# Later closing of a GELU chunk and one logarithm burst per scan chunk

### Which function is being tuned?

```
def _L1_ffn(x, ...):                    # GELU experts, E = 8, hidden 128..512 each
    h = x @ down_w + down_b             # 256 -> 128
    logits = x @ router_w + router_b - 1e-7 * cost
    topv, topi = top_k(softmax(logits), 2)
    gate = softmax(topv)
    for k in range(2):
        acc = sum over e of gelu(gelu(h * mask_e) @ w1_e + b1_e) @ w2_e + b2_e
        out = out + acc * gate[k]
    out = out + 0.1 * (gelu(gelu(h) @ shared_w1 + b1) @ shared_w2 + b2)
    return out @ up_w + up_b + gelu(x) @ core_w + core_b

def _L1_attn(x, ...):                   # selective scan, 16 states
    A = -exp(A_log)
    delta, B, C = split(x @ x_proj_w.T)
    delta = softplus(delta @ dt_proj_w.T + dt_proj_b)
    h[t] = exp(delta[t] * A) * h[t-1] + (delta * x)[t] * B[t]
    return sum over states of h * C + x * D
```

### What does the change do?

In the GELU stages the down product of a unit comes four units after its up product, where it was three, and the ring of hidden units has seven places for six. `mix`, `finish` and `add` of a chunk move to units 4, 5 and 9 of the next chunk, the tasks of the next chunk's routing move some units later, and the index search is taken out of `pick` as `hits`. The first two chunks stand ahead of the loop on VectorE and TensorE. In the scan stage both exponentials and then both logarithms of the softplus are done together at slots 25 and 26, and the tasks that prepare the next chunk are cut into smaller ones and move to other slots.

```diff
@@ -541,7 +541,8 @@
...
-        RING = 6
+        RING = 7
+        LAG = 4
...
+        def ring(u):
+
+            return u % RING
@@ -718,6 +719,9 @@
...
+
+            def hits(c):
+                base = c * STEPS + CHOOSE
                 for t in range(CT):
                     last = dve.max_index(top_at[:, t, :], top_p[:, t, :], probs[:, t, :])
                 last.then_inc(chain, 1)
@@ -780,23 +784,30 @@
...
-            def chunk(c, par, norm_ahead=True, last=False):
...
                 for u in range(3, UNITS):
                     hidden(c, par, u)
                     low(c, par, u - 1)
+                    if not first:
+                        if u == 4:
+                            mix(c - 1, 1 - par)
+                        if u == 9:
+                            add(c - 1)
                     if not last:
-                        if u == 6:
+                        if u == 7:
                             choose(c + 1)
-                        if u == 8:
+                        if u == 10:
                             pick(c + 1)
-                        if u == 9:
+                        if u == 11:
+                            hits(c + 1)
+                        if u == 12:
                             low_h(c + 1, 1 - par)
-                        if u == 10:
+                        if u == 13:
                             weigh(c + 1)
                     if norm_ahead:
-                        if u in range(13, 13 + CT):
-                            norm_stats(c + 2, u - 13)
-                        if u == 13 + CT:
+                        if u in range(14, 14 + CT):
+                            norm_stats(c + 2, u - 14)
+                        if u == 14 + CT:
                             norm_gather(c + 2)
...
                     low(c + 1, 1 - par, 0)
-                mix(c, par)
-                if not last:
                     hidden(c + 1, 1 - par, 2)
                     low(c + 1, 1 - par, 1)
-                add(c)
@@ -828,12 +837,16 @@
...
-            with dve.Fori(0, CHUNKS // 2 - 1) as pair:
+            chunk(0, 0, first=True)
+            chunk(1, 1)
+            with dve.Fori(1, CHUNKS // 2 - 1) as pair:
                 c = pair * 2
                 chunk(c, 0)
                 chunk(c + 1, 1)
             chunk(CHUNKS - 2, 0, norm_ahead=False)
             chunk(CHUNKS - 1, 1, norm_ahead=False, last=True)
+            mix(CHUNKS - 1, 1)
+            add(CHUNKS - 1)
@@ -929,15 +942,15 @@
...
-                        if u == 5:
+                        if u == 7:
                             core_in(c + 1, 1 - par)
-                        if u == 7:
-                            h_in(c + 1, 1 - par)
-                        if u == 8:
+                        if u == 9:
                             exps(c + 1)
                         if u == 10:
+                            h_in(c + 1, 1 - par)
+                        if u == 12:
                             tanhs(c + 1)
-                        if u == 13:
+                        if u == 15:
                             keep_gates(c + 1)
@@ -1048,31 +1061,32 @@
...
-            def chunk(c, par, last=False):
+            def chunk(c, par, first=False, last=False):
                 for u in range(3, UNITS):
                     up(c, par, u)
-                    down(c, par, u - 3)
+                    if u >= LAG:
+                        down(c, par, u - LAG)
+                    elif not first:
+                        down(c - 1, 1 - par, UNITS + u - LAG)
+                    if u == 5 and not first:
+                        finish(c - 1, 1 - par)
                     if not last:
                         if u == 3:
                             turn_half(c + 1, 0)
                         if u == 4:
                             turn_half(c + 1, 1)
-                        if u == 5:
+                        if u == 6:
                             route(c + 1)
-                        if u == 7:
+                        if u == 9:
                             h_out(c + 1)
-                        if u == 13:
+                        if u == 15:
                             turn_gates(c + 1)
-                if not last:
-                    up(c + 1, 1 - par, 0)
-                down(c, par, UNITS - 3)
-                if not last:
-                    up(c + 1, 1 - par, 1)
-                down(c, par, UNITS - 2)
-                down(c, par, UNITS - 1)
-                if not last:
-                    up(c + 1, 1 - par, 2)
-                finish(c, par)
+                for u in range(UNITS, UNITS + LAG - (0 if last else 1)):
+                    if not last:
+                        up(c + 1, 1 - par, u - UNITS)
+                    down(c, par, u - LAG)
+                if last:
+                    finish(c, par)
@@ -2052,9 +2068,9 @@
...
-                        if n == 2:
+                        if n == 1:
                             norm_stats(c + 1)
-                        if n == 7:
+                        if n == 8:
                             split_bc(c, par)
                         if n in (12, 13):
                             soft(c + 1, 1 - par, n - 12)
@@ -2107,8 +2123,8 @@
...
-                    if s in (25, 26) and not last:
-                        dus(c + 1, 1 - par, s - 25)
+                    if s in (27, 28) and not last:
+                        dus(c + 1, 1 - par, s - 27)
@@ -2148,12 +2164,16 @@
...
-            def logs(beside, m):
+            def exps(beside):
+                for m in range(KD):
+                    act.wait_ge(s_act, used_act(beside, DT0 + m))
+                    act.activation(z_exp[:, m, :], z_abs[:, m, :], ACT.Exp, scale=-1.0).then_inc(s_zexp, 1)
+
+            def logs(beside):
                 c = chunk_of(beside)
-                act.wait_ge(s_act, used_act(beside, DT0 + m))
-                act.activation(z_exp[:, m, :], z_abs[:, m, :], ACT.Exp, scale=-1.0).then_inc(s_zexp, 1)
-                act.wait_ge(s_zexp, 2 * c + m + 1)
-                act.activation(z_log[:, m, :], z_exp[:, m, :], ACT.Ln, bias=const["one"][:, 0:1]).then_inc(s_log, 1)
+                for m in range(KD):
+                    act.wait_ge(s_zexp, 2 * c + m + 1)
+                    act.activation(z_log[:, m, :], z_exp[:, m, :], ACT.Ln, bias=const["one"][:, 0:1]).then_inc(s_log, 1)
@@ -2172,19 +2192,19 @@
...
-                        if s == 8:
+                        if s == 10:
                             norm_apply(c + 1)
-                        if s == 11:
-                            keep(c, par, TA, xnT[:, 1 - par, 0, :])
-                            keep(c, par, TB, xnT[:, 1 - par, 1, :])
-                        if s == 14:
+                        if s in (15, 16):
+                            keep(c, par, TA + s - 15, xnT[:, 1 - par, s - 15, :])
+                        if s == 19:
                             keep(c, par, LOW, low[:, :])
-                        if s == 19:
-                            for m in range(KD):
-                                biased(c, par, m)
-                        if s in (20, 21):
-                            logs(c, s - 20)
-                        if s == 23:
+                        if s in (23, 24):
+                            biased(c, par, s - 23)
+                        if s == 25:
+                            exps(c)
+                        if s == 26:
+                            logs(c)
+                        if s == 27:
                             keep(c, par, BCT, bcT[:, 1 - par, :])
@@ -2208,27 +2228,30 @@
...
+            def turn_half(beside, at, k):
+                if k == 0:
+                    pe.wait_ge(s_xn, chunk_of(beside) + 1)
...
+                for t in range(CT):
+                    last = pe.transpose(bank(at, TA + k)[:, t * P:(t + 1) * P], xn[:, t, k * P:(k + 1) * P], const["ident"][:, :])
+                last.then_inc(s_fill, 1)
+
+            def project_low(beside, at, par):
                 pe.wait_ge(s_act, used_act(beside, TB))
                 for k in range(KD):
                     last = pe.matmul(bank(at, LOW)[0:RANK, :], w["low"][:, k, :], xnT[:, par, k, :], start=(k == 0), stop=(k == KD - 1))
                 last.then_inc(s_fill, 1)
...
+
+            def project_bc(at, par, ts):
+                for t in ts:
                     for k in range(KD):
...
+                if ts[-1] == CT - 1:
+                    last.then_inc(s_fill, 1)
@@ -2282,19 +2305,23 @@
...
-                        if s == 7:
-                            turn_halves(c, par)
-                        if s == 9:
-                            project(c, par, 1 - par)
-                        if s == 13:
+                        if s in (7, 8):
+                            turn_half(c, par, s - 7)
+                        if s == 12:
+                            project_low(c, par, 1 - par)
+                        if s in (13, 14):
```

(49 more changed lines are left out.)

### What did one profiled run look like?

The page is one execution under the profiler, slowest core; times in us unless marked ns, Lnnn a source line. Parts: engine busy times, 40 slices in busy tenths (PEclk is TensorE's granted clock), DMA queues, the critical chain, the costliest instruction groups (busy, mean ns, idle before and its releaser), DMA issues. The chain is left out here.

```text
span 3112.1 us, 45512 instructions
## 1 busy us (share of the span) xinstructions
PE 2627.9 (84%) x12888; PEld 1682.6 (54%) x12888; DVE 2094.2 (67%) x4272; ACT 1494.1 (48%) x2758; POOL 770.8 (25%) x734
## 2 busy tenths in 40 slices
PE   6999986898988997799996999967677777689987
PEld 5888853344444443688884666642232222366665
DVE  5666577667666673466554776758888888667765
ACT  3323222366666665232324565555555555365654
POOL 1000010122322333110001211116565666412110
PEclk9999988799999999799997999978888889799998
DMA  4211136122222220221110111100000000011102
GB/s 149 69 58 49 64 120 197 35 64 70 66 63 68 64 64 26 85 69 59 52 59 28 55 48 33 55 10 1 1 0 0 0 0 1 3 52 55 54 27 82
DMA packets 128293, 159.97 MB, mean 51 GB/s; under 512 B 20672, under 2 KB 83072, under 8 KB 127824
## 3 DMA queue, kind: packets, MB, share of 16 engines
q1 hardware_dynamic: 128176, 158.60, 17.1%
HBM read 131.91 MB, written 26.25 MB: 51 GB/s over the span
## 5 line engine op out<-in xcount | busy, mean ns | idle before, releaser
L1669 DVE TENSOR_REDUCE a_max_of<-a_a 128x1 f32<-128x512 f32 (+3 forms) x768 | 397.4, 553 | 178.1 <-PE a_a L1746 113.8
L1596 ACT ACTIVATE a_probs<-a_b 128x512 f32<-128x512 f32 (+3 forms) x768 | 340.3, 505 | 201.5 <-PE a_b L1758 191.6
L2107 POOL TENSOR_TENSOR a_hc<-a_h,a_c_bc 128x512 f32<-128x512 f32 x256 | 324.4, 1272 | 99.9 <-DVE a_h L2024 80.1
L2261 PE MATMUL a_y<-a_hc,w_ident 128*128 128x512 f32 x512 | 307.5, 714 | 39.1 <-POOL a_hc L2107 38.5
L921 ACT ACTIVATE a_u<-a_u,w_f_b 128x512 f32<-128x512 f32 x336 | 221.4, 659 | 241.3 <-PE a_u L1021 237.5
L1743 PE MATMUL a_a<-a_k_stack,a_q_stack 96*128 96x512 bf16 (+3 forms) x768 | 258.2, 346 | 75.9 <-DVE a_max_of L1669 36.6
L755 DVE SCALAR_TENSOR_TENSOR a_hid<-a_u,a_gelu_b,a_gate_bc 128x512 f32<-128x512 f32 x320 | 238.0, 748 | 120.5 <-ACT a_u L921 58.8
L374 ACT ACTIVATE a_silu<-a_x 128x512 f32<-128x512 f32 x160 | 95.5, 597 | 458.6 <-PE a_x L464 458.6
L233 DVE TENSOR_TENSOR a_prod<-a_silu,a_x 128x512 f32<-128x512 f32 x160 | 109.9, 687 | 233.4 <-PE a_x L470 231.9
L1758 PE MATMUL a_b<-a_q_stack,a_k_stack 99*128 99x512 bf16 (+3 forms) x768 | 246.2, 336 | 13.9 <-ACT a_probs L1596 10.8
L1550 POOL TENSOR_SCALAR_AFFINE_SELECT a_probs<-a_probs 128x512 f32<-128x512 f32 x128 | 81.2, 634 | 481.9 <-ACT a_probs L1596 481.9
(11 more groups left out here) (247 smaller groups left out, 6266.1 us busy)
## 6 DMA issues: line engine op xcount, KB each, us to landing
a_gate_bc<-gate_rows SPq DMA_DIRECT2D x288, 256.0 KB, 3.9
qk_parts<-a1i_parts SPq DMA_DIRECT2D x96, 128.0 KB
v_rows<-a1i_v_pad SPq DMA_DIRECT2D x8, 1024.0 KB, 5.3
a_v_group<-v_rows SPq DMA_DIRECT2D x16, 512.0 KB, 4.5
a_inv_wide<-den_rows SPq DMA_DIRECT2D x64, 128.0 KB, 2.7
a_q_stack<-qk_parts SPq DMA_DIRECT2D x32, 192.0 KB, 3.0
a_k_stack<-qk_parts SPq DMA_DIRECT2D x96, 64.0 KB, 3.0
a_k_stack<-qk_parts SPq DMA_DIRECT2D x32, 192.0 KB, 3.2
```

The costliest lines, as they stand in the source:

```text
L1596: act.activation(probs[:, j % 2, h, lo:hi], b_ps[:, n % 3, lo % HALF:(hi - 1) % HALF + 1], ACT.Exp, scale=float(T) ** -0.5).then_inc(s_exp, 1)
L1669: dve.tensor_reduce(max_of[:, lo // HALF, h, i:i + 1], a_ps[:, n % 2, 0:hi - lo], AX.X, ALU.max).then_inc(s_Ac, 1)
L2107: pool.tensor_tensor(hc[:, s % 4, :], h[:, s % 4, :], c_bc[:, (s // 2) % 2, :], ALU.mult).then_inc(s_hc, 1)
L2261: pe.matmul(y_ps[:, m, :], const["ident"][:, :], hc[:, s % 4, :], start=(s < 2), stop=(s >= SLOTS - 2)).then_inc(s_y, 1)
```

### How fast was the old version?

| What | Value |
| --- | --- |
| Time, median of 3 runs | 3112.25 us (3108.84 to 3115.38) |
| Time of the profiled execution | 3113.82 us |
| Its span | 3112.1 us |
| TensorE busy over the span | 2627.9 us (84%) |
| VectorE busy over the span | 2094.2 us (67%) |
| ScalarE busy over the span | 1494.1 us (48%) |
| First GELU stage, 1691 to 2020 us: TensorE busy | 300.06 of 329.00 us |
| First GELU stage, 1920 to 1940 us: granted clock of TensorE | 0.91 |
| One scan chunk, 2239.66 to 2317.43 us: VectorE busy | 63.86 of 77.77 us |
| One scan chunk: a table load of ScalarE before a logarithm | 1.28 us |

### What happened to the run time?

Faster: a run takes 2.4% less time than it did.

The kernel after takes 3039.83 us (median of four runs, 3030.93 to 3041.31) against 3113.82 us before (median of four as well): a ratio of 0.9756, with a 95% interval of 0.9741 to 0.9772, or 74 us less. The profiled execution has a span of 3039.6 us against 3112.1 us.

A forecast was written before the change was run, and what follows sets the result against it. TensorE was taken to pace the GELU stages and VectorE the scan. Savings of 62 and 20 us sum to 82 us, taken as 76 us, giving 3036 us, between 2995 and 3085.

The forecast's parts named there:

- 62 us from the GELU stages: GELU stages: 4.1 us a chunk less over 16 chunks, the first and last gaining less, about 62 us.
- 20 us from the scan: Scan: 2.6 us from table loads and perhaps 0.3 us from spreading bias passes, 2.9 us in seven chunks, 20 us.
- 6 us taken off: Whole kernel: the sum of 82 us is taken as 76, since part of the waits will come back elsewhere.
- The low halves: GELU stages: a lag of four takes 1.6 of the 2.6 us a chunk that TensorE waits for low halves.
- The chunk end: GELU stages: closing a chunk inside the next one takes 1.4 of 1.8 us of waiting for the mixed accumulator.
- The slow clock: GELU closing products: slow tiles right behind the accumulator wait cost 1.8 us a chunk, of which 1.1 us goes.
- their copies landing late for VectorE: GELU gates, strongest way to a slower end: late spread idles TensorE, 6 us lost in each of 14 chunks, 3120 us.
- The two table loads less a chunk: Scan: one burst drops two of four table loads of 1.28 us a chunk, 2.6 us out of waits for decays.
- the spread of B: Scan: VectorE's 3.1 us a chunk of waiting for TensorE's spread of B stays, TensorE standing in front as before.

### Why the prediction held in sum, and where it did not

The forecast was 76 us less: 62 us from the GELU stages and 20 us from the scan, with 6 us taken off for waits that come back. 74 us were measured. That the sum is so near is luck in part: in the traces the GELU stages gave 21 us less than forecast, and in place of that stand 7 us more from the scan, the 6 us taken off, and 5 us that lie ahead of all three stages, in code that did not change.

**Main cause.** Some 41 to 47 us come from the GELU stages: by their own spans 40.7 us, and with the GELU part of the change alone the kernel took 47 us less. About 25 us come from the scan, and nearly all of those from doing both logarithms in one burst: that alone took 24 us off, and VectorE's waits for decays fell from 31.5 to 5.1 us. In the GELU stages half of the 40.7 us is less idle time of TensorE (89.0 to 69.3 us) and half is less busy time for the same instructions (725.6 to 704.5 us). Part of the busy time is the clock: over the six middle chunks of a stage the granted clock rose from 0.97 and 0.96 to 1.00. How much is open: with only the down products one unit later that clock was 0.99, and the busy time of those chunks fell from 518.3 to 510.9 us, where the whole change has 496.4 us.

**The low halves: right in kind, too small.** The step gave the one more unit between up and down product 1.6 us a chunk. TensorE's waits for low halves fell from 36.3 to 1.3 us in both stages, 2.2 us a chunk. With that unit as the only change they went as well, and the kernel took 30 us less.

**The chunk end: too large.** Closing a chunk inside the next one was to save 1.4 us of waiting in each chunk. It fell from 24.0 to 7.9 us in both stages, 1.0 us a chunk.

**The slow clock: near in size by luck, wrong in cause.** The step put 1.8 us a chunk of slow closing products down to the wait right ahead of them, that for VectorE's bias on the accumulator, and expected some 18 us back. Before, once TensorE had come to full clock in each of the two stages, twelve stretches of low clock followed in them, not one in each of 16 chunks, and seven of the twelve come behind a wait of 2.2 to 2.5 us for a low half, in the middle of a chunk. With only the down products one unit later, the wait at the chunk end stayed at 1.78 us, and in nine of twelve places the products behind it ran at full clock (a tile of 1.39 us, where it was 2.09 us). With that unit taken back and the rest of the change kept, no such stretch was left, and none either after, where TensorE waits 1.6 us for the gates fourteen times. So either part keeps the clock up, nearly or wholly, and neither wait by itself brings it down each time. What of TensorE's earlier activity decides it was not settled; nor was the moved closing run without the later routing tasks.

**What came back: missed, and not all of it is time.** The prediction allowed 6 us in all. By the waits, TensorE now stands 22.3 us in the two stages for the gates of the next chunk, and 7.5 us more for hidden units. The prediction had looked at the gates from the other side, at their copies landing late for VectorE; those waits stayed at 6.3 and 6.4 us. But the 22.3 us are not the price of that wait: with the gates' tasks one unit later it vanished, and the twelve middle chunks became only 0.1 to 0.5 us shorter each. With the down products back at three units behind, it vanished too, 35.0 us of waits for low halves stood in its place, and the stages were 1.5 us longer. The waits that a step takes away or leaves do not add up to the time of a chunk here; what holds a chunk at 43.5 to 44 us was not found.

**Where the 62 us failed.** The step was 4.1 us in each chunk, over 16 chunks, the first and last gaining less. The twelve middle chunks gained 3.4 us each, 40.6 us where 4.1 us would have been 49 us. The first and last chunks of the two stages, to which the sum gave the other 13 us, gained 0.1 us: over the start of the first stage, up to its second chunk, the granted clock was 0.72 against 0.78 before, and it took 73.3 us against 70.9 us, which the 73.4 us against 76.5 us of the second stage just make good.

**The scan: 20 us forecast, 26.8 us in the trace.** The two table loads less a chunk held: 30 loads around the logarithms became 15, each 1.28 us, 19.2 us. The Trainium skill, page "ScalarE: Activation LUTs", section "What ACT_TABLE_LOAD costs", gives about 1283 ns for the load and 1380 ns more for a drain. The trace agrees with the load and not with the drain: a decay ends at 2265.76 us, the load starts at 2265.78 us, and the logarithm starts at 2267.07 us, 1.31 us for the whole switch. VectorE's waits for decays fell by more than the loads, from 31.5 to 4.7 us. That TensorE would stand in front of the spread of B as before held in kind, but the wait was to stay and it grew: VectorE's wait for it rose from 17.5 to 26.1 us, and TensorE's wait for the norm of ScalarE from 9.7 to 24.7 us. Not counted were the time ahead of the scans in which VectorE waited for nothing that the profile shows, 20.9 to 4.0 us, and its wait for the logarithms, 10.2 to 19.6 us. What was not counted largely cancels, so the nearness of the 20 us is luck in part.

### What carries over to other kernels?

Before adding up the waits that a change removes, follow the engine to the next task on its list and ask whether that task's input is ready any earlier: here an engine set free from two waits ran into a third that had been hidden behind them. And do not price a wait by its length alone: when this third one was taken away as well, 1.6 us a chunk, the chunk became at most 0.5 us shorter. Compare chunk with chunk from the middle of a stage, where start and end do not blur it. Two remedies for idle time of one engine overlap, so their worth is measured by leaving each out of the whole as well as by doing each alone. Where ScalarE alternates between two tables, bring the work of one table together first; here that was one small part of the change and gave 24 us, against 19.2 us by its load times.

### What did the runs show of the hardware that was not expected?

The same idle time of TensorE, 1.8 us at the chunk end, was followed by some 4 us of lower granted clock before (0.55 and 0.60 over 1922 to 1926 us) in five of twelve places, and with the down products one unit later, where the waits for low halves earlier in the chunk were gone, in three of twelve. Waits of 2.2 to 2.5 us for a low half were followed by the lower clock in seven of fourteen places (0.59 and 0.56 over 1758 to 1762 us), waits of 1.6 us for the gates in none of fourteen.

And stages whose code is untouched moved: the first GELU stage began between 1650.3 and 1659.6 us in the traces of these kernels, and the same GELU code took 773.8 and 768.8 us in two traces. A difference of a few us in the total has to be sought in the stage itself, and there chunk by chunk.
